# Angle stage of a graph network: three operands moved into one PSUM bank, a product ring of three, and target gathers issued first in the attention layers

### Which function is being tuned?

```python
def _transformer_conv(x, src, tgt, edge_attr, ...):      # attention layer, run three times
    q, k, v = x @ Wq + bq, x @ Wk + bk, x @ Wv + bv      # 2 heads of 128
    e = edge_attr @ We
    alpha = (q[tgt] * (k[src] + e)).sum(-1) / sqrt(128)
    a = exp(alpha - segment_max(alpha, tgt)[tgt])
    a = a / segment_sum(a, tgt)[tgt]
    out = segment_sum((v[src] + e) * a[..., None], tgt).mean(axis=1)
    return out + x @ Wskip + bskip

def _L3_gnn_ref(edge_state, lg_edge_index, angle_emb, ...):   # angle stage, 8 heads of 16
    q, k, v = edge_state @ Wq + bq, edge_state @ Wk + bk, edge_state @ Wv + bv
    e = angle_emb @ We
    alpha = einsum('ehd,ehd->eh', q[dst], k[src] + e) / sqrt(16)
    attn = ...                                                # softmax over the edges of one dst
    out = segment_sum(attn[:, :, None] * (v[src] + e), dst)
    x_r = edge_state @ Wskip + bskip
    beta = sigmoid(concat([out, x_r, out - x_r]) @ Wbeta)
    out = beta * x_r + (1 - beta) * out
    out = layer_norm(out) * ln_gamma + ln_beta
    return edge_state + relu(out)
```

### What does the change do?

In the angle stage the product ring `p_q` goes from four PSUM banks to three. The bank that comes free, `beside`, holds the norm's weight and bias (copied there once, after they are halved), the kept value `kept_v`, and the shares `co.b`, all of which were in SBUF. In the attention layers the two target gathers of a chunk are issued ahead of its first source gather, on a semaphore of their own, and the fill waits for that one in place of the one that counts all nine gathers.

```diff
 class Coef:
-    def __init__(self, sb, H, small=1.0):
+    def __init__(self, sb, H, small=1.0, b=None):
...
-        self.b = sb("cb", [P, 2, H, J])
+        self.b = sb("cb", [P, 2, H, J]) if b is None else b
...
 conv:
-        GOT = 16 * (J + len(targets))
+        GOT, TARGETS = 16 * J, 16 * len(targets)
+        targets_in = [sem(f"targets_in{u}") for u in range(UB)]
...
                         wait(pool, scored, c.count(J, j + 1 - 3 * J), passed)
+                        for r in targets if j == 0 else ():
+                            pool.indirect_dma_start(xd[:, i, r, :], None, table,
+                                                    bass.IndirectOffsetOnAxis(ap=rec[:, i, PLACE, r : r + 1], axis=0)).then_inc(targets_in[i], 16)
                         pool.indirect_dma_start(xs[:, i, j, 0:D], None, table,
                                                 bass.IndirectOffsetOnAxis(ap=rec[:, i, SRC, j : j + 1], axis=0)).then_inc(got_in[i], 16)
-                        if j in targets:
-                            pool.indirect_dma_start(xd[:, i, j, :], None, table,
-                                                    bass.IndirectOffsetOnAxis(ap=rec[:, i, PLACE, j : j + 1], axis=0)).then_inc(got_in[i], 16)
...
                     if n == 0:
-                        wait(dve, got_in[i], (c.use(UB) + 1) * GOT, passed)
+                        wait(dve, targets_in[i], (c.use(UB) + 1) * TARGETS, passed)
...
 angle:
-        q = sb("q", [P, 4, D])
+        q = sb("q", [P, 3, D])
-        kept_v = sb("kept_v", [P, H * V])
-        co = Coef(sb, H)
...
-        p_q = [psum(f"p_q{i}") for i in range(4)]
+        p_q = [psum(f"p_q{i}") for i in range(3)]
+        beside = psum("beside")
+        ln_g, ln_b, kept_v = beside[:, 0:D], beside[:, D : 2 * D], beside[:, 2 * D : 2 * D + H * V]
+        share_at = 2 * D + H * V
+        co = Coef(sb, H, b=beside[:, share_at : share_at + 2 * H * J].rearrange("p (i h j) -> p i h j", i=2, h=H))
...
-        two, four = lambda c, j: (c.u * J + j) % 2, lambda c, j: (c.u * J + j) % 4
+        two, three = lambda c, j: (c.u * J + j) % 2, lambda c, j: (c.n * J + j) % 3
...
-                    m, r = p_q[four(c, j)], p_o[two(c, j)]
-                    wait(pe, scored, c.count(J, j - 3))
+                    m, r = p_q[three(c, j)], p_o[two(c, j)]
+                    wait(pe, scored, c.count(J, j - 2))
...
+                begin(dve.tensor_copy(ln_g, k.ln_g[:]))
+                begin(dve.tensor_copy(ln_b, k.ln_b[:]))
...
-                    at["kept"] = order.put(dve.tensor_tensor(heads(kept_v[:], V), heads(prev, V),
+                    at["kept"] = order.put(dve.tensor_tensor(heads(kept_v, V), heads(prev, V),
...
-                    ins = dve.tensor_tensor(v, v, kept_v[:], ALU.add)
+                    ins = dve.tensor_tensor(v, v, kept_v, ALU.add)
...
-                        at["affine"] = order.put(dve.tensor_tensor(v, v, every(k.ln_g), ALU.mult))
+                        at["affine"] = order.put(dve.tensor_tensor(v, v, every(ln_g), ALU.mult))
...
-                        at["affine"] = order.put(dve.tensor_tensor(v, v, every(k.ln_b), ALU.add))
+                        at["affine"] = order.put(dve.tensor_tensor(v, v, every(ln_b), ALU.add))
```

More of the change, by code:

```diff
@@ L2669, in angle @@
         flat = lambda t: t.rearrange("p j d -> p (j d)")
-        every = lambda g: g[:].unsqueeze(1).to_broadcast([P, J, D])
-        two, four = lambda c, j: (c.u * J + j) % 2, lambda c, j: (c.u * J + j) % 4
+        every = lambda g: g.unsqueeze(1).to_broadcast([P, J, D])
+        two, three = lambda c, j: (c.u * J + j) % 2, lambda c, j: (c.n * J + j) % 3
         w_loads = [(w_all[:], k.angle_w), (b_all[:], k.angle_b), (k.ln_g[:], A["L3_gnn_ln_gamma"].partition_broadcast(P)),
@@ L2785, in values @@
                     act.wait_ge(made, c.count(J, j + 1))
-                    act.activation(q[:, four(c, j), :], p_q[four(c, j)][:, 0:D], ACT.Copy, scale=scale)
-                    act.activation(value_of(r, j), p_q[four(c, j)][:, 2 * D : QKV], ACT.Copy)
+                    act.activation(q[:, three(c, j), :], p_q[three(c, j)][:, 0:D], ACT.Copy, scale=scale)
+                    act.activation(value_of(r, j), p_q[three(c, j)][:, 2 * D : QKV], ACT.Copy)
                     act.activation(z[:, c.slot(RING), j, :], p_o[two(c, j)][:, 0 : D + 1], ACT.Copy).then_inc(v_out, 1)
@@ L2840, in products @@
                 def products(c, j):
-                    i = four(c, j)
+                    i = three(c, j)
                     dve.wait_ge(v_out, c.count(J, j + 1))
@@ L3030, in _ @@
                 pool.wait_ge(fetched, 32)
-        merge = merge_parts(k, sb, sem, p_t, p_q[0:2], p_q[2:4], p_o, co, heads(value_of(UB - 1, J - 1), V), heads(kept_row[:, 0 : H * V], V),
+        merge = merge_parts(k, sb, sem, p_t, p_q[0:2], [p_q[2], beside], p_o, co, heads(value_of(UB - 1, J - 1), V), heads(kept_row[:, 0 : H * V], V),
                       kept_row[:, H * V : H * V + H], kept_row[:, H * V + H : KEPT_A], fix, V)
```

### What did one profiled run look like?

How to read it: one execution, slowest core, us unless ns; L and a number is a source line. 1 busy time by engine, 2 the same in 40 slices (tenths; PEclk the granted TensorE clock), 3 DMA queues, 4 the chain that set the end, 5 groups by cost and what they waited for, 6 DMA issues and landing times. The chain is left out here.

```text
span 8142.7 us, 118345 instructions
## 1 busy us (share of the span) xinstructions
PE 5027.9 (62%) x28599; PEld 3896.2 (48%) x28599; DVE 5466.9 (67%) x27589; ACT 4664.2 (57%) x13867; POOL 4117.9 (51%) x4100
## 2 busy tenths in 40 slices
PE   0132222222388887688885777783888668777773
PEld 0011212222267676577774666662544456555552
DVE  3294556666477777577775888884555686877777
ACT  0000466666467677477774777783333565666665
POOL 7603455655355553555544445534554344666665
PEclk9965555555588888799997899996988899888886
DMA  3202677544355555344443555553443783333331
GB/s 111 88 0 58 104 142 136 116 103 103 97 172 176 169 172 162 120 155 165 155 155 115 154 160 160 161 155 116 155 141 133 236 275 136 127 117 125 117 127 59
DMA packets 653964, 1105.44 MB, mean 136 GB/s; under 512 B 276883, under 2 KB 411870, under 8 KB 653144
## 3 DMA queue, kind: packets, MB, share of 16 engines
q1 hardware_dynamic: 514840, 817.11, 32.4%
q0 software_dynamic: 137088, 280.47, 13.7%
q10 hardware_dynamic: 1344, 0.30, 0.0%
HBM read 579.18 MB, written 545.27 MB: 138 GB/s over the span
## 5 line engine op out<-in xcount | busy, mean ns | idle before, releaser
L1890 POOL DMA_INDIRECT xs<-tab,rec x1176 | 1183.6, 1006 | 1174.9 <-DVE cA L2106 541.0
L2106 DVE CUSTOM_DVE_ANT_0 junk<-p_y,xs 128x129 f32<-128x129 f32 x2352 | 589.3, 289 | 630.5 <-PE p_y L1948 221.8
L1948 PE MATMUL p_y<-w_all,xt 128*128 128x258 f32 x2352 | 793.2, 422 | 67.4 <-issue 45.1
L2141 DVE SCALAR_TENSOR_TENSOR st<-st,cg 128x128 f32<-128x128 f32 x2352 | 719.6, 348 | 147.4 <-ACT st L2017 77.1
L1944 PE MATMUL p_a<-w_all,xt 128*128 128x128 f32 x2352 | 536.5, 313 | 455.8 <-ACT xt L2008 365.4
L2017 ACT ACTIVATE st<-xs,cb 128x128 f32<-128x128 f32 x2352 | 809.0, 397 | 1.4 <-DVE cg L1608 0.9
L2025 ACT ACTIVATE z<-p_a 128x384 f32<-128x384 f32 x1176 | 573.9, 488 | 405.5 <-PE p_a L1785 277.6
L1418 POOL DMA_INDIRECT in<-in_x,rec x392 | 387.8, 989 | 764.4 <-DMA rec<-meta 655.9
L2008 ACT ACTIVATE xt<-p_t 128x256 f32<-128x256 f32 (+1 forms) x1221 | 448.6, 368 | 532.3 <-DMA xsrc<-got 329.9
L1042 PE MATMUL p_m<-b_rows,ones_bf 3*128 3x512 bf16 x224 | 103.8, 464 | 904.2 <-ACT z L1085 540.4
L1944 PEld LDWEIGHTS p_a<-w_all,xt 128*128 128x128 f32 x2352 | 387.0, 207 | 546.7 <-ACT xt L2008 436.1
(11 more groups left out here) (766 smaller groups left out, 17015.8 us busy)
## 6 DMA issues: line engine op xcount, KB each, us to landing
states<-st SPq DMA_DIRECT2D x168, 910.0 KB
own<-tab SPq DMA_DIRECT2D x168, 448.0 KB
tab<-o SPq DMA_DIRECT2D x168, 448.0 KB
runs<-run SPq DMA_DIRECT2D x112, 448.0 KB
tab<-out SPq DMA_DIRECT2D x112, 448.0 KB
x<-tab SPq DMA_DIRECT2D x112, 448.0 KB
xd<-tab SPq DMA_DIRECT2D x168, 192.0 KB
angles<-st SPq DMA_DIRECT2D x56, 532.0 KB
```

Source lines behind the costliest of these rows:

```text
L1890: pool.indirect_dma_start(xs[:, i, j, 0:D], None, table, bass.IndirectOffsetOnAxis(ap=rec[:, i, SRC, j : j + 1], axis=0)).then_inc(got_in[ ...
L1948: ins = pe.matmul(p_y[two(c, i)][:, 0 : H * X1], xt[:, four(c, i), 0:D], k.w_qk[:], start=True, stop=True)
L2106: ins = dve.tensor_tensor_reduce(junk[:, two(c, j), h], p_y[two(c, j)][:, h * X1 : (h + 1) * X1], xs[:, c.slot(UB), j, :], scale, 0.0, ALU ...
L2141: ins = dve.scalar_tensor_tensor(mine[:, h, :], prev[:, h, :], co.g[:, c.slot(2), h, j : j + 1], mine[:, h, :], ALU.mult, ALU.add)
```

### How fast was the old version?

| | |
|---|---|
| Time, median of 3 runs (lowest, highest) | 8,200.55 us (8,135.43, 8,219.32) |
| The profiled execution: its time, its span | 8,144.36 us, 8,142.7 us |
| Busy share of the span: TensorE, weight load, VectorE, ScalarE, GpSimd | 62%, 48%, 67%, 57%, 51% |
| Busy in the angle stage, 7,000 to 7,500 us: TensorE, VectorE, ScalarE, GpSimd | 389.75, 398.71, 338.35, 332.22 us |
| Busy in an attention layer, 4,000 to 4,200 us: the same | 167.50, 150.89, 147.34, 99.38 us |
| Wait of VectorE ahead of the fill's first copy (L2125) for the target gathers, 2,700 to 5,600 us | 38.9 us in 4 waits |

### What was predicted before the run?

The prediction took no engine to be full in the angle stage, with VectorE waiting for ScalarE's evacuation. Terms of 0, -20 and -8 us gave 8,200 - 28, about 8,172 us, range 8,100 to 8,230.

### Faster or slower?

The edit cost 2.1% of the run time.

| | Before | After |
|---|---|---|
| Time, median of 10 runs (lowest, highest) | 8,182.92 us (8,135.43, 8,219.32) | 8,353.67 us (8,331.67, 8,374.29) |
| The profiled execution: its time, its span | 8,144.36 us, 8,142.7 us | 8,364.83 us, 8,363.1 us |

The kernel became slower: the ratio is 1.021, with a 95% interval of 1.0185 to 1.0235, or +171 us between the medians. The two profiled executions lie further apart, 220 us, because that of before is a quick one (39 us under its median) and that of after a long one (11 us over).

The account below looks back on a forecast made before the run.

Parts of the forecast that it names:

- The gathers come early enough whatever their order: Attention layers: GpSimd stood 541 us waiting for scores, so gather order is harmless; a fifth of the fill's 38.9 us goes, -8 us.
- The shorter transfers in the angle stage: Angle stage: less contention with VectorE could free 90 us of GpSimd time; about a quarter reaches the end, -20 us.
- The moves do not shorten VectorE's operations: Angle stage: operands in PSUM cost VectorE near the same per element and start as in SBUF, 0 us.
- The ring of three costs almost nothing: Angle stage: TensorE is seldom over two columns ahead and waited 0.3 us for slots, so three slots cost almost nothing.
- the strongest rival: Angle stage: VectorE's chunk-end block makes the ring stop TensorE, 2.3 us in each of 56 chunks, 8,330 us; over 1% slower 0.05.

### Why was the prediction wrong?

The prediction was 8,172 us, no change; the kernel took 8,354 us, 171 us more than the 8,183 us of the kernel before. The main cause is the new place of the two target gathers: they lengthen the unbroken run of gathers that GpSimd issues at a chunk's head, and beside such a run TensorE's results reach ScalarE and VectorE late. With the attention part of the change alone the kernel took 8,166.5 us against 8,101.3 us, 1.08% more (0.5 to 1.7%), and the middle one of the three attention layers 1,141 us against 1,068 us. The second cause is the operands moved to PSUM in the angle stage, 0.56% (0.3 to 0.8%); there the waits for TensorE and ScalarE grew, and how PSUM brings that about is open.

- **"The gathers come early enough whatever their order", -8 us: this step failed, by about +65 us in place of -8.** The gathers were never late, that part was right: in the middle layer the target rows were asked for 21.6 us ahead of their use before and 36.1 us after. What the step put at nothing, without a reason, is what gathers do to other engines while they run. It took GpSimd's 541 us of waiting for scores as leave to put the gathers in any order. After the change GpSimd waited for scores just as long (541.0 us over the attention layers), so its idle time was not used up; but the run of back-to-back gathers grew from 5.7 to 6.7 in the middle layer, and ScalarE's carry of transposed operands, which starts 0.4 us after their recorded end when no gather is near, started 3.4 us after it beside three (both in the attention part alone). Two edits tell the run from the order: with the new order and every gather paced by a score one chunk later the kernel fell to 7,868.5 us, 3% under before; with the old order and two gathers more at a chunk's head, which nothing reads, it rose to 8,551.9 us. The run's length is not the whole account: in the first attention layer it grew from 5.8 to 6.5 with the attention part alone, and that layer's time did not grow. The gain that was meant is there and small: over the attention layers the fill's waits for target rows fell from 74.5 to 26.7 us, and VectorE's next step then waited 21.8 us for source rows, for which it had not waited before.
- **The shorter transfers in the angle stage, -20 us: the shortening came, its worth did not.** The transfers went from 1,159 and 1,082 ns to 1,039 and 988 ns. The Trainium skill, on its page "SBUF — State Buffer", section "Who interferes with whom", states that a VectorE operation with two SBUF inputs contends with a GpSimd instruction that reads SBUF; these numbers agree. But the step took the recorded length of a transfer for GpSimd's time: with a ring of three in both, close transfers started 1.299 us apart with the operands in SBUF and 1.275 us with them in PSUM. Nor was GpSimd what the stage waited for: it took 1,397 us with them in SBUF and 1,454 us with them in PSUM. The 20 us became about 57 us the other way. Issuing the stage's gathers three columns later took the stage to 1,319 us with the operands in PSUM, so that here too the time of the gathers matters.
- **The moves do not shorten VectorE's operations, 0 us: right.** The affine took 1,080 ns from PSUM and 1,082 ns from SBUF, the addition of the kept value 292 and 294 ns.
- **The ring of three costs almost nothing: right, and with it the strongest rival fell.** That rival said that the ring would stop TensorE for a column in each chunk, at some 2.3 us a time, for which no row was given, and give 8,330 us. The time came close to that (8,354 us) by chance, for another reason: the ring of three alone took 8,096.1 us against 8,101.3 us, a ratio of 0.9991 (0.9972 to 1.0009). After the whole change TensorE did wait for a slot, 31.6 us over the angle stage against 1.5 us before, but with the ring of three alone 4.1 us: the ring by itself does not make these waits.

A reading of the trace that was missed: in the kernel before, too, ScalarE's carry started 2.92 us after the transposes beside three gathers and 0.42 us beside none. That was in the middle attention layer. The row that named a DMA of the kernel's first layer as what ended ScalarE's idle time, 330 us of it in the attention layers, was the sign that something else held it.

### What carries over to other kernels?

Idle time of GpSimd does not say that its gathers may stand anywhere in it: before gathers are moved forward, count how many will stand back to back, and look at when the consumers of TensorE's results start beside such a run. If they start late, try gating the gathers by later work; here gathers moved forward and paced a chunk later came out 3% faster than before, where the move forward alone cost 1%. An operand moved to another memory, or a transfer made shorter, shifts when other engines issue: forecast that shift, not only the engine time that it saves.

### What did the runs show of the hardware?

- TensorE's results came late beside back-to-back indirect gathers of GpSimd: in the middle attention layer, with the attention part of the change alone, 0.41 us from the recorded end to the consumer's start with no gather near and 3.41 us with three. In one stretch ScalarE, VectorE and TensorE stood for 2.4 us; GpSimd's last gather of the run had ended 1.5 us before they went on. What holds the results up isn't shown. The Trainium skill, "SBUF — State Buffer", section "Who interferes with whom", states of the engines' access to SBUF that TensorE and ScalarE never wait on anyone; by that rule the delay would not come from there, which no run here tests.
- The recorded end of a TensorE instruction is not when its result can be used: transposes recorded as ended at 3,556.46 us released ScalarE at 3,563.15 us. The Trainium skill, "Perfetto Trace Analysis", section "Tensor Engine Instruction (MATMUL, LD_WEIGHTS)", says that this end is estimated and that the semaphore goes out after PSUM's acknowledgement; the trace agrees that the two differ, here by 6.7 us.
- A GpSimd clearing of about 120 ns behind each transfer did not space the transfers: those that follow each other closely started 1.278 us apart with it and 1.275 us without, since the pause between two transfers took it in. The kernels with it took 0.4% more than those without, at the edge of the intervals.
